# Two graph layers on 12500 nodes: weights loaded beside another stage, one-hot halves stored apart and read by two engines, edge rows read in one run

## The diff under test

Three things change. First, the loads of the weights are issued behind the two loads of keys, in the block that examines the destinations; the matrices that are to be padded are cleared in the constants' block, and the scaling and the small products of the weights stand behind the ranking. Second, the one-hot of a pair is stored as two halves, each one run of 490 elements; of every four pairs, ScalarE reads the second half of three, and VectorE that of the fourth, with a maximum as for the first half. Third, a row of layer two carries one more component of the direction (326 elements in place of 325). In the last stage the four rows of a partition lie without gaps and come in one run; what the stage adds lies behind them, and a matmul reads its 384 columns as two runs of 192. Four products become two of 384 elements, one difference becomes two, and the subtraction before the one-hot is folded into the comparison.

```diff
-B_Y, B_W4V, B_SRC, B_SH, B_W2V, B_W0, B_DOT, ROW_B = 0, 32, 128, 129, 133, 229, 293, 325
+B_Y, B_W4V, B_SRC, B_SH, B_W2V, B_W0, B_DOT, ROW_B = 0, 32, 128, 129, 134, 230, 294, 326
...
+        @block.vector
+        def _(dve):
+            for k in ("s1", "v0", "v1", "fc1_1", "fc2_1", "outv_1", "outv_2", "outv_4"):
+                nc.vector.memset(Wn[k][:, :], 0.0).then_inc(cleared, 1)
+            dve.wait_ge(cleared, 8)
 
...
+            for to, of in loads:
+                sp.dma_start(to, of).then_inc(weights_in, 16)
...
-        hot = [a.sb(f"hot{i}", [P, nb, PAIR], BF16) for i in range(UNROLL)]
+        hot = [a.sb(f"hot{i}", [P, 2, nb, RANKED], BF16) for i in range(UNROLL)]
...
-        ranked, read = ([a.sem(f"{name}{h}") for h in range(2)] for name in ("ranked", "read"))
+        ranked = [a.sem(f"ranked{h}") for h in range(2)]
+        read, shared_read, act_read = a.sem("read"), a.sem("shared_read"), a.sem("act_read")
+        SHARED = UNROLL - 1
         block = ctx.enter_context(nc.Block())
 
         def half(x, h):
-            return x[:, :, h * RANKED:(h + 1) * RANKED]
+            return x[:, h, :, :].rearrange("p b c -> p (b c)")
+
+        def ranks(v, h):
+            return ranks_ps[v][h][:, 0:W].rearrange("p (b c) -> p c b", c=RANKED)
+
+        def wait_for_reader(eng, h, q, u, k):
+
+            if h == 0:
+                eng.wait_ge(read, q + 1)
+            elif u == SHARED:
+                eng.wait_ge(shared_read, k + 1)
+            else:
+                eng.wait_ge(act_read, k * SHARED + u + 1)
...
-                        pe.wait_ge(read[h], q - 1)
+                        wait_for_reader(pe, h, *shifted(q, u, k, -2))
...
+                if u == SHARED:
+                    return
                 act.wait_ge(ranked[1], q + 1)
-                ranks = ranks_ps[u % 2][1][:, 0:W].rearrange("p (b c) -> p b c", c=RANKED)
                 for c in range(RANKED):
-                    last_ = nc.scalar.activation(unread[u % 2][:, c, :], ranks[:, :, c], ACT.Relu, bias=less[:, :],
+                    last_ = nc.scalar.activation(unread[u % 2][:, c, :], ranks(u % 2, 1)[:, c, :], ACT.Relu, bias=less[:, :],
                                                  accum_out=place[:, bass.ds(q * PAIR + RANKED + c, 1)])
-                last_.then_inc(read[1], 1)
+                last_.then_inc(act_read, 1)
...
-                nc.vector.tensor_tensor(hot[u][:, :, :], C["block_ramp"][:, :, :], bcast(blk[:, bass.ds(q * PAIR, PAIR)], 1, nb),
-                                        ALU.is_equal).then_inc(hot_ready, 1)
+                nc.vector.tensor_tensor(hot[u][:, :, :, :], bcast(C["block_ramp"][:, :, 0:RANKED], 1, 2),
+                                        bcast(blk[:, bass.ds(q * PAIR, PAIR)].rearrange("p (h c) -> p h c", h=2), 2, nb), ALU.is_equal).then_inc(hot_ready, 1)
 
             def pick(q, u, k):
 
                 dve.wait_ge(ranked[0], q + 1)
-                nc.vector.tensor_reduce(place[:, bass.ds(q * PAIR, RANKED)],
-                                        ranks_ps[u % 2][0][:, 0:W].rearrange("p (b c) -> p c b", c=RANKED), AXX, ALU.max)\
-                    .then_inc(read[0], 1)
+                nc.vector.tensor_reduce(place[:, bass.ds(q * PAIR, RANKED)], ranks(u % 2, 0), AXX, ALU.max).then_inc(read, 1)
+
+            def pick_shared(q, u, k):
+
+                dve.wait_ge(ranked[1], q + 1)
+                nc.vector.tensor_reduce(place[:, bass.ds(q * PAIR + RANKED, RANKED)], ranks(u % 2, 1), AXX, ALU.max)\
+                    .then_inc(shared_read, 1)
 
             def step(q, u, k):
                 pick(q, u, k)
 
                 if not (isinstance(q, int) and q >= n - 2):
                     hot_pair(*shifted(q, u, k, 2))
+                if u == SHARED:
+                    pick_shared(q, u, k)
...
+            if n >= UNROLL:
+                by_max = place[:, 0:n // UNROLL * UNROLL * PAIR].rearrange("p (k u c) -> p k u c", u=UNROLL, c=PAIR)[:, :, SHARED, RANKED:PAIR]
+                link(nc.vector.tensor_scalar(by_max, by_max, -BEYOND, 0.0, ALU.add, ALU.max))
...
+def weight_loads(Wd, Wn):
+
+
+    loads = []
+    for i, m in enumerate(("Ws_l1_a", "Ws_l1_c", "Ws_sc_a", "Ws_sc_c")):
+        loads.append((Wn["s0"][0:MS, i * MS:(i + 1) * MS], Wd["L0_gnn_" + m][:, :]))
...
+def prepare_weights(nc, C, Wn, loaded, n_loads):
...
-        @block.sync
-        def _(sp):
-            sp.wait_ge(zeroed, 8)
-            for to, of in loads:
-                sp.dma_start(to, of).then_inc(loaded, 16)
...
-            dve.wait_ge(loaded, 16 * len(loads))
+            dve.wait_ge(loaded, 16 * n_loads)
...
-                nc.scalar.copy(row[u][:, :, B_SRC:B_SRC + 5], ids[u][:, :, R_SRC:R_SRC + 5]).then_inc(tail_ready, 1)
+                nc.scalar.copy(row[u][:, :, B_SRC:B_SRC + 6], ids[u][:, :, R_SRC:R_SRC + 6]).then_inc(tail_ready, 1)
...
-    CROSS, YSH, WIDE = ROW_B, ROW_B + 96, ROW_B + 192
+    CROSS, YSH, MADE = 0, 96, 192
+    ROWS = TILES * ROW_B
     ctx = ExitStack()
     with ctx:
         a = Names(nc, ctx, "edge1")
-        row = [a.sb(f"row{i}", [P, TILES, WIDE]) for i in range(U)]
+        room = [a.sb(f"row{i}", [P, 2 * (ROWS + TILES * MADE)]) for i in range(U)]
+        row = [x[:, 0:ROWS].rearrange("p (j w) -> p j w", j=TILES) for x in room]
+        own = [x[:, ROWS:ROWS + TILES * MADE].rearrange("p (j w) -> p j w", j=TILES) for x in room]
...
+        def triple(x, lo):
+            return x[:, :, lo:lo + 96].rearrange("p j (c f) -> p j c f", c=3)
+
+        def message(u, j):
+
+            first, second = j * ROW_B + B_W2V, ROWS + j * MADE
+            return room[u][:, first:2 * second - first].rearrange("p (t w) -> p t w", t=2)[:, :, 0:MADE]
...
-                sp.dma_start(row[u][:, :, 0:ROW_B], group_rows(rows_b, found[0], G1)).then_inc(in_[u], 16)
+                sp.dma_start(row[u], group_rows(rows_b, found[0], G1)).then_inc(in_[u], 16)
...
-                nc.vector.tensor_tensor(local[v][:, :], row[u][:, :, B_SRC], table[:, 1, bass.ds(i, 1)].to_broadcast([P, TILES]),
-                                        ALU.subtract).then_inc(local_ready, 1)
-                nc.vector.tensor_tensor(left[v][:, :, 0:2, :], wv[:, :, 1:3, :], bcast(direction(u, 2, 4), 3, MV), ALU.mult)
-                nc.vector.tensor_tensor(right[v][:, :, 1:3, :], wv[:, :, 0:2, :], bcast(direction(u, 2, 4), 3, MV), ALU.mult)
-                nc.vector.tensor_tensor(left[v][:, :, 2, :], wv[:, :, 0, :], bcast(direction(u, 1, 2)[:, :, 0], 2, MV), ALU.mult)
-                nc.vector.tensor_tensor(right[v][:, :, 0, :], wv[:, :, 2, :], bcast(direction(u, 1, 2)[:, :, 0], 2, MV), ALU.mult)\
-                    .then_inc(halves_ready, 1)
-                dve.wait_ge(local_ready, i + 1)
+
+                nc.vector.tensor_tensor(left[v][:, :, :, :], wv, bcast(direction(u, 1, 4), 3, MV), ALU.mult)
+
+                nc.vector.tensor_tensor(right[v][:, :, :, :], wv, bcast(direction(u, 2, 5), 3, MV), ALU.mult).then_inc(halves_ready, 1)
 
                 if not before(i, 2):
                     dve.wait_ge(summed, i - 1)
-                nc.vector.tensor_tensor(hot[v][:, :, :], bcast(C["node_ramp"][:, :], 1, TILES), bcast(local[v][:, :], 2, P),
-                                        ALU.is_equal).then_inc(hot_ready, 1)
+                nc.vector.scalar_tensor_tensor(hot[v][:, :, :], bcast(C["node_ramp"][:, :], 1, TILES), table[:, 1, bass.ds(i, 1)],
+                                               bcast(row[u][:, :, B_SRC], 2, P), ALU.add, ALU.is_equal).then_inc(hot_ready, 1)
                 dve.wait_ge(halves_ready, i + 1)
-                nc.vector.tensor_tensor(triple(u, CROSS), left[v][:, :, :, :], right[v][:, :, :, :], ALU.subtract).then_inc(crossed, 1)
+
+                out = triple(own[u], CROSS)
+                nc.vector.tensor_tensor(out[:, :, 0:2, :], left[v][:, :, 0:2, :], right[v][:, :, 1:3, :], ALU.subtract)
+                nc.vector.tensor_tensor(out[:, :, 2, :], left[v][:, :, 2, :], right[v][:, :, 0, :], ALU.subtract).then_inc(crossed, 1)
...
-                    last_ = nc.tensor.matmul(aps[u][:, 0:AGG1], hot[v][:, j, :], row[u][:, j, B_W2V:WIDE],
+                    last_ = nc.tensor.matmul(aps[u][:, 0:AGG1].rearrange("p (t w) -> p t w", t=2), hot[v][:, j, :], message(u, j),
...
-        constants(nc, C)
-        prepare_weights(nc, C, Wd, Wn)
-        examine_destinations(nc, C, A["dst_and_end"], cols, nb, n_edges, counts[1], unsorted)
+        weights_in = a.sem("weights_in")
+        loads = weight_loads(Wd, Wn)
+        constants(nc, C, Wn)
+        examine_destinations(nc, C, A["dst_and_end"], cols, nb, n_edges, counts[1], unsorted, loads, weights_in)
         count_edges(nc, C, "count_src", A["src"], cols, nb, total, counts[0])
         rank(nc, C, "rank_src", A["src"], cols, nb, pos_b, total, counts[0])
+        prepare_weights(nc, C, Wn, weights_in, len(loads))
...
```

(91 more changed lines are left out.)

## The program it belongs to

```python
h = relu(layernorm(x))
w0, w1, w2, w3, w4 = split(relu(edge_feature @ W_fc1) @ W_fc2, [64, 128, 160, 192])
xs, xv = (s @ W_nl0)[dst], (v @ W_nl1)[dst]        # 64 scalars, 32 vectors of a node
sh1 = sqrt(3) * rhat                               # direction of the edge, three components
tp = concat([w0 * xs, w3 * dot(xv, sh1), (w1 * xs)[:, :, None] * sh1[:, None, :],
             w2[:, :, None] * xv, w4[:, :, None] * cross(xv, sh1)])
agg = segment_sum(tp, src, num_segments=N) / 32
out = x + gate(agg @ W_out + skip)
```

## Where the time went without the edit

| | |
|---|---|
| median of 3 runs | 7179.62 us (7175.7 to 7182.31) |
| the profiled execution | 7209.19 us, span 7207.6 us |
| busy share of the span | PE 92%, DVE 82%, ACT 65%, POOL 51% |
| weights, until the examination's first load | 42.6 us |
| examination, first load to last instruction | 42.6 to 65.1 us |
| ranking, 157 pairs: busy in 200 to 250 us | PE 50.00, DVE 39.25 (63 instructions), ACT 50.00 (313 instructions) of 50 us |
| ranking: mean of an instruction | ACT activation 685 ns with its accumulator read 548 ns (overlapping), DVE one-hot 670 ns, DVE maximum 669 ns |
| last edge stage, 488 groups: busy in 6000 to 6100 us | PE 96.91 (285 matmul records, 8 a group), DVE 98.34, ACT 92.70 of 100 us; DMA share 0.85 |
| last edge stage: mean of a DVE instruction | one-hot 682 ns, running sum 605, difference (384 elements) 549, products of 256 elements 416, of 128 elements 282, subtraction 156 |

### One profiled run, no edit

One profiled execution on the slowest core, in us unless ns is written; L12 is line 12 of the kernel. 1 busy time (PEld: TensorE's weight loads), 2 busy tenths in 40 slices (PEclk: granted clock), 3 DMA queues, 4 the chain that ended last, 5 costly groups with the idle time before them and its releaser, 6 DMA issues. The chain is left out here.

```text
span 7207.6 us, 170928 instructions
## 1 busy us (share of the span) xinstructions
PE 6638.1 (92%) x30921; PEld 4564.2 (63%) x30921; DVE 5884.2 (82%) x15737; ACT 4706.9 (65%) x17656; POOL 3687.2 (51%) x4040
## 2 busy tenths in 40 slices
PE   3929899999999999898999999999999799999998
PEld 1306555555555555577888888888888455554557
DVE  5767688888888888655777777777777799999996
ACT  1934577777777777554555555555555699999994
POOL 0004677777777777633777777777777200000002
PEclk8969899999999999899999999999999899999999
DMA  0034333333333333865666666666665588888888
GB/s 22 0 113 112 76 74 77 79 79 81 83 84 85 87 87 88 62 164 168 195 191 188 190 184 186 183 186 179 182 178 142 149 252 252 251 252 247 250 247 272
DMA packets 1104908, 1077.63 MB, mean 150 GB/s; under 512 B 403728, under 2 KB 1012532, under 8 KB 1104140
## 3 DMA queue, kind: packets, MB, share of 16 engines
q1 hardware_dynamic: 910748, 622.46, 32.9%
q0 software_dynamic: 194096, 454.49, 21.4%
HBM read 716.62 MB, written 622.92 MB: 186 GB/s over the span
## 5 line engine op out<-in xcount | busy, mean ns | idle before, releaser
L1601 POOL DMA_INDIRECT edge_gath<-x,edge_src x1760 | 1701.1, 967 | 614.6 <-issue 543.7
L2104 POOL DMA_INDIRECT rows_by_source<-route_row,route_at x1760 | 1712.3, 973 | 573.7 <-issue 527.7
L2232 PE MATMUL edge_a<-edge_row,edge_hot 128*128 128x384 f32 x3904 | 1334.8, 495 | 85.5 <-ACT edge_row L2173 77.8
L2173 ACT ACTIVATE edge_row<-edge_row 128x32 f32<-128x32 f32 x5856 | 1271.6, 307 | 145.2 <-DMA edge_row<-rows_by_source 141.9
L1739 PE MATMUL edge_a<-edge_msg,edge_hot 128*128 128x384 f32 x3520 | 1269.4, 504 | 0.7 <-DVE edge_acc L1676 0.7
L2232 PEld LDWEIGHTS edge_a<-edge_row,edge_hot 128*128 128x128 f32 x3904 | 701.8, 189 | 717.9 <-issue 266.6
L1739 PEld LDWEIGHTS edge_a<-edge_msg,edge_hot 128*128 128x128 f32 x3520 | 639.7, 192 | 705.5 <-issue 354.4
L1632 ACT ACTIVATE edge_msg<-edge_ws,edge_ids 128x64 f32<-128x64 f32 x3520 | 882.7, 335 | 1.1 <-DVE edge_ws L1711 1.1
L1500 POOL DMA_DIRECT2D out<-node_out x98 | 53.0, 541 | 1489.8 <-DVE node_out L1438 1454.4
L2056 PE MATMUL route_w<-all_fc,route_hid 128*128 128x224 f32 x3520 | 744.0, 354 | 0.3
L1755 PEld LDWEIGHTS edge_w<-all_fc,edge_hid 100*128 100x128 f32 x3520 | 604.4, 192 | 157.1 <-ACT edge_hid L1640 42.0
(11 more groups left out here) (276 smaller groups left out, 12190.3 us busy)
## 6 DMA issues: line engine op xcount, KB each, us to landing
edge_row<-rows_by_source SPq DMA_DIRECT2D x488, 650.0 KB
agg<-edge_acc SPq DMA_DIRECT2D x1368, 192.0 KB
route_node<-mixed SPq DMA_DIRECT2D x880, 80.0 KB
route_feat<-in_feat SPq DMA_DIRECT2D x880, 64.0 KB
node_agg<-agg SPq DMA_DIRECT2D x196, 192.0 KB
edge_gath<-x,edge_src POOLq DMA_INDIRECT x1760
rows_by_source<-route_row,route_at POOLq DMA_INDIRECT x1760
kept<-node_x POOLq DMA_DIRECT2D x98, 176.0 KB
```

The source lines that it names most:

```text
L1601: pool.indirect_dma_start(out=gath[u % SLOTS][:, j, :], out_offset=None, in_=x1, in_offset=bass.IndirectOffsetOnAxis(ap=src[u][:, j:j + 1] ...
L2104: pool.indirect_dma_start(out=rows_b, out_offset=bass.IndirectOffsetOnAxis(ap=at[u][:, j:j + 1], axis=0), in_=row[u][:, j, :], in_offset=N ...
L2173: last_ = nc.scalar.activation(triple(u, YSH)[:, j, c, :], row[u][:, j, B_Y:B_Y + MV], ACT.Copy, scale=direction(u, c, c + 1)[:, j, :])
L2232: last_ = nc.tensor.matmul(aps[u][:, 0:AGG1], hot[v][:, j, :], row[u][:, j, B_W2V:WIDE], start=j == 0, stop=j == TILES - 1)
```

## A guess before measuring

Each stage had its own limit: weight-load issue at the start, 1.40 us a pair in the ranking, TensorE's 2.62 us a group in the last edge stage. Gains 22 + 34 + 64 = 120 us gave 7060 us, between 7020 and 7112.

## Timing with the edit

New time over old: 0.9909, so faster.

The change makes the kernel faster, by about half of what was forecast: 7116.33 us (median of 4 runs, 7112.24 to 7123.95) against 7180.97 us before (4 runs). The ratio is 0.9909, with a 95% interval from 0.9894 to 0.9925. The time lies outside the predicted range, 4 us above its upper end.

What follows compares the result with a forecast made beforehand.

Steps and rivals of the forecast that it cites:

- the last edge stage: Last edge stage: a group falls from 2.81 to 2.68 us, TensorE becoming the floor; 488 groups gain 64 us.
- The weights: Start: keys load 32.8 us sooner, 5 us back for issuing weight loads, 5 for scaling after the ranking; gain 22 us.
- The ranking: Ranking: a pair falls from 1.62 to 1.40 us; 157 pairs gain 34 us.
- ScalarE at 1.22 us a pair: Ranking: giving every fourth second half to VectorE lowers ScalarE from 1.62 to 1.22 us a pair.
- The wait for loads: Last edge stage: loads in one run per partition shorten the transfers that ScalarE waits for; no separate size given.
- The jitter that the forecast allowed: Last edge stage: jitter lifts the group from TensorE's floor of 2.62 us to 2.68.
- The size of TensorE's wait: Last edge stage: TensorE waits 83.6 us, 0.19 in each of 435 groups; without it a group needs 2.62 us.
- the long runs help: Last edge stage: loads in one run per partition shorten the transfers that ScalarE waits for; no separate size.
- The strongest way to slower: Last edge stage: TensorE streams two runs of 192 slower, 3.23 us a group, plus 215 us, near 7340; slower overall 0.03.
- The one-hot's doubled rate: Ranking, smaller risk: runs of five lose VectorE's doubled rate, 0.67 becomes about 1.05 us, ranking loses 27 us; slower overall 0.03.
- The longer rows: Layer-two rows grown from 325 to 326 elements were to cost nothing visible.

## Looking back

### Why the prediction was wrong

The main cause of the measured outcome: of the 120 us forecast, 64 were to come from the last edge stage, and it gave 18.6, because that stage waited for its loads, with four row buffers, and turned most of the work that VectorE lost into more waiting. With eight row buffers, PSUM tiles and running sums the same change took 7060.7 us in place of 7116.3 (7068.8 when only the row buffers were eight, 7123.7 when only the tiles and sums were). Of the 58 us that the stages fell short of the forecast, this one has 45 and the ranking 15. From the starts of VectorE's first product of each group:

| last edge stage, us a group | four row buffers | eight row buffers |
|---|---|---|
| before | 2.827 | 2.744 |
| changed | 2.789 | 2.665 |
| changed, rows with gaps in SBUF | 2.820 | |

**The weights.** The forecast was 22 us: the keys' load 32.8 us sooner, 5 back for a block that has to issue all weight loads, 5 back for the scaling behind the ranking. It measured 24.4: 29.6 us sooner at the ranking, 5.2 back. Right, and for the reasons given: the examination's work ended at 30.4 us, but the next load was issued only at 36.5, behind the last of the weights.

**The ranking.** The forecast was 34 us for 157 pairs, from 1.62 to 1.40 us a pair; it measured 19 (253.5 to 234.5 us, 1.49 us a pair). That both halves of the change were needed was right: sharing alone, with the old layout, left TensorE at six matmuls of 0.26 us, busy 100%, and took 241.3 us; the layout alone, with ScalarE reading all second halves, took 252.5 us, 1 us less than before. The step that failed is the one that put ScalarE at 1.22 us a pair, three quarters of 1.62. That is an average, and the turns do not average out. ScalarE reads three pairs in a row, 4.87 us, and the first of its next three lies in the same one of the two PSUM sets as the last that it read. So TensorE can start on that half only when ScalarE is done, and ScalarE idles until TensorE's three matmuls for it have ended (start us, duration us, engine and line, instruction, idle time before it):

```profile
254.27 0.38 PE L490 MATMUL rank_src_ranks<-rank_src_hot,all_later 128*128 128x490 bf16 x1 [0.20 <-ACT rank_src_unread L514]
254.49 0.37 PE L490 MATMUL rank_src_ranks<-rank_src_hot,all_same 128*128 128x490 bf16 x1
254.70 0.37 PE L500 MATMUL rank_src_ranks<-rank_src_hot,all_before 128*128 128x490 bf16 x1
```

```profile
255.21 0.34 ACT L514 ACTIVATE rank_src_unread<-rank_src_ranks,rank_src_less 128x98 f32<-128x98 f32 x1 [0.99 <-PE rank_src_ranks L500]
```

From the end of ScalarE's third pair to its next start are 1.08 us, every time: 4.87 + 1.08 = 5.95 us for four pairs, 1.49 a pair. More PSUM sets or another order of the turns were not tried. VectorE was 97% busy, but its records overlap: by the distances of their starts where nothing waits, one-hot 0.68 us and maximum 0.58, it needs 1.40 us a pair, which is what was forecast, and that by luck. The one-hot was priced as before, 0.67 us, and went to 0.76 as its innermost runs fell from ten elements to five; by starts, VectorE with the old one-hot would have needed 1.30.

By the Trainium skill (Vector Engine (DVE) Microarchitecture Reference, section 5.1), an operation with two 16-bit sources in the doubled mode takes its pairs of elements from the whole stream, so that a pair may span two rows of odd length. The trace agrees: 980 elements in 0.76 us are 0.78 ns each, where the one-hots of the counting stage, with one element of a source repeated, took 6.82 us for 6400, 1.07 ns each. But not without a cost, 0.09 us here.

**The last edge stage.** The failed step reads: VectorE goes from 2.72 to 2.58 us a group, the loads in one run shorten what ScalarE waits for, TensorE without its waits needs 2.62, so that becomes the floor, with some jitter 2.68.
- The wait for loads was taken to go away by itself. It did not. A load may start only when the group four before it has been summed. In the changed kernel the way round is, in medians: 0.68 us to the load's issue, 4.25 until it has landed, 0.02 to ScalarE's start, 2.65 for its twelve products, 0.24 to TensorE, 2.76 for its matmuls: 10.60 us. Four groups at VectorE's own 2.66 us are 10.65. So a median load just fits, and any slower one (one in ten takes 5.4 us or more) makes its group late. In the kernel before, the same sum is 10.98 us against 4 x 2.744 = 10.98. When VectorE gets faster, nothing in that ring does. The jitter that the forecast allowed, 0.06 us a group, was in fact 0.12 (2.789 against VectorE's 2.665).
- The size of TensorE's wait was misread. Its 83.6 us of idle time up to 6900 us were shared out over 435 groups, 0.19 us each, but half of it, 40.9 us, is one wait before the stage's first matmul, and the groups have 0.10 us each (line below). That 2.62 us was still near what TensorE can do (the closest starts of two groups are 2.58 us apart, eight matmuls of 0.32) is luck.
- VectorE's own group, measured where no wait came between, went from 2.74 to 2.66 us, not to 2.58. Most of the missing 0.08 us is the fold: the instruction of three operands takes 751 ns where the comparison took 682, so leaving out the 156 ns subtraction won 0.02 us. With the subtraction put back the stage took the same time, 1357.6 us against 1358.1. This error alone would have cost nothing of the forecast: with eight row buffers the stage took 2.665 us a group, less than the 2.68 forecast.
- That the long runs help was right, but not how: not the transfer, the issue and the way to the first packet became shorter, and the load landed 0.3 us sooner after its issue. It brought 15 of the 18.6 us (with gaps between the rows, again in runs of 1304 bytes, the stage took 1373.4 us). VectorE's saving brought the other 3 us or so with four row buffers and is worth 39 with eight.

The single wait, in the waits of the kernel before, 5600 to 5700 us (total, times, longest):

```profile
PE edge_a L2232 <- ACT edge_row L2173: 40.9, 1, 40.9
```

A sign of this was in the row of the kernel before: ScalarE's and TensorE's idle time there ended on a DMA or on ScalarE behind it. A wait that ends on a DMA for want of a free buffer does not shrink when an engine that doesn't free the buffer gets faster.

**The rivals.** The strongest way to slower, TensorE reading its message in two runs of 192 at a loss, did not come: two matmuls start 0.32 us apart in the median before and after. (Its price was 0.42 us for each of 488 groups, 205 us and not the 215 stated.) The one-hot's doubled rate held, as said. The longer rows cost nothing that shows: the stage that scatters them runs from 3405.1 to 5653.0 us before and 3343.9 to 5591.7 changed, 2247.9 and 2247.8 us.

**What stays open.** A load that lands 0.24 us sooner (4.25 against 4.49 with gaps) shortens the period by 0.031 us and not by a quarter of it, 0.06. Part of the answer is that not every group waits: VectorE's idle time ended on a load before 96 of 488 groups in the changed kernel and before 123 with gaps. Why loads of one size take from 3.8 to 5.4 us (the middle 80% of them) is not known, and no depth between four and eight was tried.

### What to carry to other kernels

Before pricing saved work on an engine that is 98% busy, look for a ring: if its idle time, however small, ends on loads, write down the way from a buffer's release to its next release (issue, transfer, every reader) and compare it with the number of buffers times the period; when the two are near, deepen the ring first, or the saved work turns into waiting. And when two engines stand near each other at the bound, as ScalarE at 1.62 and TensorE at 1.54 us here, expect each half of a change to be worth little alone. When one of them is relieved of one turn in four, follow the turns in their order before taking three quarters of its time: with two buffers the free turn was not carried over to the others, and 1.22 us a pair on paper came out at 1.49. Where the profile names the end of a wait for several signals, check it with the distance to each candidate over many waits: the true one keeps the same distance.

### What the runs showed of the hardware

- A bf16 moving operand read in runs of five elements out of ten costs TensorE 0.26 us for 490 columns, and one unbroken run 0.21, at the same granted clock of 1.00. A float32 one of 384 elements in two runs of 192 costs no more than in one: 0.32 us between starts in both.
- The same bf16 comparison of 980 elements takes VectorE 0.67 us with inner runs of ten and 0.76 with inner runs of five; from its start to the next instruction's it is 0.58 and 0.69.
- A scalar_tensor_tensor of 512 float32 elements takes 751 ns where the tensor_tensor takes 682, and its successor starts 0.66 us behind it instead of 0.60.
- SyncE issues a load of 652 KB in 0.33 us as 128 runs of 5216 bytes, in 0.57 us as 512 runs of 1304. The first packet starts 0.96 and 1.36 us after the start of the issue, and from first to last packet it is 2.93 and 2.75 us.
- A float32 load of 652 KB on its way to 128 partitions, beside stores of 192 KB, took from 3.8 to 5.4 us from issue to landing (the middle 80% in the changed kernel), 4.25 in the median.
